# An adjacency matrix kept by strips of edges, or by tiles of nodes

### Which function is being tuned?

```python
Wh = h @ W + b
sim = dot(Wh[row], Wh[col]) / max(|Wh[row]| * |Wh[col]|, EPS)      # one value per edge
base = adj_v * softplus(deg_coeff[0] * deg_v + deg_coeff[1]) * (row != col)
prop_pos = segment_sum(base * relu(sim) * Wh[col], row)             # row = src, col = dst
prop_neg = segment_sum(base * -relu(-sim) * Wh[col], row)
out = scale * (coeff[0] * prop_pos + coeff[1] * prop_neg + coeff[2] * Wh)
```

### What was edited?

The adjacency becomes one matrix of target nodes by source nodes in HBM. Each strip is stored at the row of its first node (read into a register from a small table), where it overlaps the strip before. So that the overlapping store holds all that the earlier one held, the column of the node that two strips share is carried on: VectorE copies it out of the finished strip and into column 0 of the next. The dense stage then works by pairs of 128-node tiles, 25 pairs (the last with one tile) instead of 28 pairs of strips, and uses `unit_t` and `skip` directly: the table of `Wh` rows, its stores and loads, and the copies of unit vectors go. The tables for bases and seams are prepared ahead of the loops.

```diff
-PAIRS = GROUPS // 2
+PAIRS = -(-NT // 2)
...
+                sp.dma_start(coming[0:ROWS - 4, :], starts).then_inc(s_first, 16)
+                sp.dma_start(coming[ROWS - 4:ROWS - 2, :], A["dst"][full:full + 1].partition_broadcast(2)).then_inc(s_first, 16)
...
+                link(dve.tensor_scalar(off_i[R, 2 * HT + 1:2 * HT + 2], coming_f[R, 1:2], float(STRIP - 1), 0.0, ALU.min, ALU.max))
...
+                link(dve.memset(bases[:, :], NPAD))
+                dve.wait_ge(s_offl, 32)
+                starts = firsts.ap().rearrange("o (g k) -> o g k", k=4)[:, :, 1]
+                dve.tensor_copy(bases[0:1, 1:G0 + 1], starts[:, 0:G0])
+                link(dve.tensor_copy(bases[0:1, G0 + 2:], starts[:, G0:]))
...
                     def store(slot, k):
+                        at = nc.values_load(bases[0:1, slot:slot + 1] if isinstance(slot, int) else bases[0:1, bass.ds(slot, 1)], engines=[SP], min_val=0, max_val=NPAD, skip_runtime_bounds_check_because="the windows were checked")
...
-                            sp.dma_start(adj.ap()[bass.ds(slot, 1), :, a * P:b * P].rearrange("o w n -> (o w) n"), turned[j][:, 0:(b - a) * P]).then_inc(s_stored[j], 16)
+                            sp.dma_start(adj.ap()[bass.ds(at, STRIP), a * P:b * P], turned[j][:, 0:(b - a) * P]).then_inc(s_stored[j], 16)
...
                             if s % SPG == 0:
                                 take(dve, s_zeroed[st])
+                                take(dve, v)
+                                dve.tensor_copy(strip[st][:, :, 0:1].rearrange("p h w -> p (h w)"), seam[:, :]).then_inc(v, 1)
...
                                 if s % SPG == SPG - 1 and k == HT - 1:
+                                    _, (coming,) = nc.values_load_multi_w_load_instructions(offs[0:1, bass.ds(i * (sept_it * 8) + (s + sept0) * 8 + HT, 1)], engines=[DVE], min_val=0, max_val=STRIP - 1, skip_runtime_bounds_check_because="the windows were checked")
+                                    take(dve, v)
+                                    dve.tensor_copy(seam[:, :], strip[st][:, :, bass.ds(coming, 1)].rearrange("p h w -> p (h w)")).then_inc(v, 1)
                                     take(dve, v)
...
-            READY = [(P * hi - 352) // 224 + 1 for hi in BOUNDS[1:-1]] + [PAIRS]
+            READY = [hi // 2 for hi in BOUNDS[1:-1]] + [PAIRS]
...
-            STEPS = ["back", "ln", "std", "ln2", "xt0", "xk0", "xt1", "xk1", "wh", "skip", "store", "nrm", "unit", "ut0", "uk0", "ut1", "uk1", "win", "load"]
+            STEPS = ["back", "ln", "std", "ln2", "xt0", "xk0", "xt1", "xk1", "wh", "skip", "nrm", "unit", "ut0", "uk0", "ut1", "uk1"]
...
-                        slot = 2 * p + (1 if 2 * p < G0 else 2)
-                        sp.dma_start(adj_b[u % NA], adj.ap()[slot:slot + 2, :, b * SB:(b + 1) * SB].rearrange("g w n -> w g n")).then_inc(s_adj[u % NA], 16)
+                        m = halves(p)
+                        sp.dma_start(adj_b[u % NA][:, 0:m, :], adj.ap()[2 * p * P:(2 * p + m) * P, b * SB:(b + 1) * SB].rearrange("(g w) n -> w g n", g=m)).then_inc(s_adj[u % NA], 16)
...
-                    sp.dma_start(wh_rows.ap().rearrange("(p n) f -> p (n f)", p=P), unit_t[:, 0:NGPAD // P * F]).then_inc(s_wz, 16)
...
-                                    sp.dma_start(wh_g[:, g:g + 1, :], wh_rows.ap()[bass.ds(at, STRIP), :].rearrange("p (o f) -> p o f", o=1)).then_inc(s_whg[c], 16)
...
-                        for h in range(2):
-                            last = pe.matmul(ps_c[u % 2][:, h, 0:SB], unit_g[h * F:(h + 1) * F, p, :], unit_t[h * F:(h + 1) * F, b * SB:(b + 1) * SB], start=True, stop=True)
+                        for h in range(halves(p)):
+                            last = pe.matmul(ps_c[u % 2][:, h, 0:SB], unit_t[h * F:(h + 1) * F, (2 * p + h) * P:(2 * p + h + 1) * P], unit_t[h * F:(h + 1) * F, b * SB:(b + 1) * SB], start=True, stop=True)
...
-                                if c == 0 and half == 0:
-                                    act.wait_ge(s_wz, 16)
...
-                                    act.activation(unit_g[h * F:(h + 1) * F, p, :], unit_t[h * F:(h + 1) * F, bass.ds(at, STRIP)], ACT.Copy).then_inc(s_win, 1)
...
-                    dve.memset(unit_t[:, :], 0.0).then_inc(s_zero, 1)
```

More of the change, by code:

```diff
@@ L43 @@
 GROUPS = ROWS // 2
-NGPAD = NPAD + P
+ADJ_ROWS = NPAD + P
 LOOPS = 7
@@ L127, in build @@
         firsts = sb("firsts", [1, 2 * ROWS], I32)
+        bases = sb("bases", [1, GROUPS + 2], I32)
+        seam = sb("seam", [P, NT])
         flags = sb("flags", [1, 2], I32)
@@ L137, in build @@
         firsts_d = nc.dram_tensor("firsts_d", [ROWS, 2], I32)
-        adj = nc.dram_tensor("adj", [GROUPS + 2, P, NPAD], F32)
-        wh_rows = nc.dram_tensor("wh_rows", [NGPAD, F], F32)
+        adj = nc.dram_tensor("adj", [ADJ_ROWS, NPAD], F32)
         sums = [[nc.dram_tensor(f"sums{l}_{k}", [TAB, F], F32) for k in range(BT)] for l in range(3)]
@@ L172, in build @@
             off_i = sb("off_i", [P, 16], I32, s1)
-            bad = sb("bad", [P, 8], F32, s1)
+            bad = sb("bad", [P, 10], F32, s1)
+            coming = sb("coming", [P, 1], I32, s1)
+            coming_f = sb("coming_f", [P, 2], F32, s1)
             turn = sb("turn", [P, 2, NA, P], F32, s1)
@@ L200, in _ @@
                     sp.dma_start(dst[0:TAILROW, :], src[0:TAILROW * ROWLEN].rearrange("(p n) -> p n", n=ROWLEN)).then_inc(s_rows, 16)
-                sp.wait_ge(s_pad, 6)
+                sp.wait_ge(s_pad, 8)
                 sp.dma_start(x_sb[0:LAST, NT - 1, :], A["x"][(NT - 1) * P:NODES, :]).then_inc(s_x, 16)
@@ L205, in _ @@
                     sp.dma_start(dst[FULLROWS:ROWS, 0:TAIL], src[FULLROWS * ROWLEN:EDGES].rearrange("(p n) -> p n", p=1)).then_inc(s_rows, 16)
-                full = (GROUPS - 1) * 2 * ROWLEN
-                sp.dma_start(first[0:ROWS - 2, 1:2], A["dst"][0:full].rearrange("(g n) -> g n", n=2 * ROWLEN)[:, 0:1]
-                             .rearrange("g (a o) -> g a o", a=1).to_broadcast([GROUPS - 1, 2, 1])).then_inc(s_first, 16)
+                group = 2 * ROWLEN
+                full = (GROUPS - 1) * group
+                starts = A["dst"][group:full].rearrange("(g n) -> g n", n=group)[:, 0:1].rearrange("g (a o) -> g a o", a=1).to_broadcast([GROUPS - 2, 2, 1])
+                sp.dma_start(first[2:ROWS - 2, 1:2], starts).then_inc(s_first, 16)
                 sp.dma_start(first[ROWS - 2:ROWS, 1:2], A["dst"][full:full + 1].partition_broadcast(2)).then_inc(s_first, 16)
+                sp.dma_start(coming[0:ROWS - 4, :], starts).then_inc(s_first, 16)
+                sp.dma_start(coming[ROWS - 4:ROWS - 2, :], A["dst"][full:full + 1].partition_broadcast(2)).then_inc(s_first, 16)
                 sp.wait_ge(s_off, 1)
@@ L305, in _ @@
                 dve.memset(row[TAILROW:ROWS, A_BASE, :], 0.0).then_inc(s_pad, 1)
+                dve.memset(first[:, :], 0).then_inc(s_pad, 1)
+                dve.memset(coming[:, :], NPAD - 1).then_inc(s_pad, 1)
+                dve.memset(seam[:, :], 0.0)
                 for w in (w0, w1, w2):
@@ L331, in _ @@
                 dve.wait_ge(s_rows, 240)
-                dve.wait_ge(s_first, 32)
+                dve.wait_ge(s_first, 64)
                 R = slice(0, ROWS)
@@ L337, in _ @@
                 link(dve.tensor_copy(first[R, 0:1], raw_d[R, 0:1]))
+                dve.tensor_copy(coming_f[R, 0:1], coming[R, :])
                 link(dve.tensor_copy(first_f[R, :], first[R, :]))
+                link(dve.tensor_tensor(coming_f[R, 1:2], coming_f[R, 0:1], first_f[R, 1:2], ALU.subtract))
                 link(dve.tensor_scalar(off_f[R, 0, :], raw_d[R, :].rearrange("p (j q) -> p j q", q=P)[:, :, 0], first_f[R, 1:2], float(STRIP - TWIN), ALU.subtract, ALU.min))
@@ L355, in _ @@
                 dve.tensor_reduce(bad[R, 3:4], key, AX.X, ALU.min)
+                dve.tensor_reduce(bad[R, 8:9], raw_d[R, :], AX.X, ALU.max)
                 link(dve.tensor_reduce(bad[R, 4:5], off_f[R, 0, :], AX.X, ALU.min))
+                dve.tensor_scalar(bad[R, 8:9], bad[R, 8:9], coming_f[R, 0:1], None, ALU.is_gt)
+                dve.tensor_scalar(bad[R, 9:10], coming_f[R, 1:2], float(STRIP - 1), None, ALU.is_gt)
                 dve.tensor_scalar(bad[R, 0:1], bad[R, 0:1], float(WIN - 1), None, ALU.is_gt)
@@ L361, in _ @@
                 link(dve.tensor_scalar(bad[R, 5:6], bad[R, 5:6], float(SLOPE_ROW * (-1 - NPAD)), None, ALU.is_lt))
+                link(dve.tensor_tensor(bad[R, 8:9], bad[R, 8:9], bad[R, 9:10], ALU.add))
+                link(dve.tensor_tensor(bad[R, 6:7], bad[R, 6:7], bad[R, 8:9], ALU.add))
                 dve.tensor_reduce(bad[R, 7:8], bad[R, 0:7], AX.X, ALU.add).then_inc(s_bad, 1)
@@ L1004, in last_rows @@
             first_row, n_rows = R1, ROWS - R1
-            before = [0] + READY[:-1]
             units, visits, first_of = [], [], []
@@ L1029, in last_rows @@
             chain = [(c, step) for c in range(NC) for step in STEPS if SIZE[c] > 4 or step not in ("xt1", "xk1", "ut1", "uk1")]
```

(49 more changed lines are left out.)

### Where does the old version spend its time?

The page is one execution under the profiler, slowest core; times in us unless marked ns, Lnnn a source line. Parts: engine busy times, 40 slices in busy tenths (PEclk is TensorE's granted clock), DMA queues, the critical chain, the costliest instruction groups (busy, mean ns, idle before and its releaser), DMA issues. The chain is left out here.

```text
span 4619.6 us, 63969 instructions
## 1 busy us (share of the span) xinstructions
PE 3172.9 (69%) x16327; PEld 1886.6 (41%) x16327; DVE 3106.5 (67%) x5197; ACT 1595.1 (35%) x3323; POOL 3216.3 (70%) x3214
## 2 busy tenths in 40 slices
PE   4577677767776777776555656555467878777897
PEld 3344445544454444544344434444232323323232
DVE  6776777767777677775545555555367877777787
ACT  3422323223232232323512112122244545555543
POOL 0577777777777777776377777777576777777464
PEclk7898988888888888888778777787689999999998
DMA  2333333333333333333322222222345656555675
GB/s 64 122 93 90 98 89 95 96 90 98 89 98 92 92 96 90 99 94 90 109 66 79 66 70 76 66 77 72 98 129 148 174 158 169 163 158 162 164 209 160
DMA packets 355351, 502.09 MB, mean 109 GB/s; under 512 B 93175, under 2 KB 215032, under 8 KB 354857
## 3 DMA queue, kind: packets, MB, share of 16 engines
q1 hardware_dynamic: 251737, 394.52, 26.2%
q0 software_dynamic: 100352, 102.96, 11.9%
q10 hardware_dynamic: 2896, 0.59, 0.1%
HBM read 290.63 MB, written 207.16 MB: 108 GB/s over the span
## 5 line engine op out<-in xcount | busy, mean ns | idle before, releaser
L834 POOL DMA_INDIRECT frows<-messages,fidx x2352 | 2292.8, 975 | 829.9 <-issue 669.6
L914 PE MATMUL fps_b<-hot_key,hot_lo 128*128 128x343 f32 x3136 | 1245.6, 504 | 415.9 <-PEq L70 409.7
L973 DVE TENSOR_TENSOR strip<-strip,fps_b 128x343 f32 x1568 | 788.9, 503 | 547.5 <-DVEq L70 532.5
L849 ACT ACTIVATE turned<-fps_t 128x512 f32<-128x512 f32 (+1 forms) x754 | 431.9, 573 | 1762.3 <-ACTq L70 1757.6
L904 PE MATMUL fps_sum<-hot,frows 128*64 128x80 f32 x4704 | 547.1, 300 | 599.9 <-PEq L70 599.9
L1173 POOL DMA_INDIRECT lrows<-messages,lidx x784 | 744.6, 950 | 287.9 <-issue 221.6
L914 PEld LDWEIGHTS fps_b<-hot_key,hot_lo 128*128 128x128 f32 x3136 | 542.5, 207 | 745.1 <-issue 697.6
L904 PEld LDWEIGHTS fps_sum<-hot,frows 128*64 128x64 f32 x4704 | 518.5, 193 | 692.3 <-issue 692.3
L943 DVE TENSOR_SCALAR hot_key<-iota_f,edge 128x343 f32<-128x343 f32 x1574 | 753.6, 479 | 0.2
L1362 ACT ACTIVATE pos<-l_c,coeff 128x896 f32<-128x896 f32 x392 | 394.6, 1007 | 550.1 <-PE l_c L1234 549.0
L1234 PE MATMUL l_c<-unit_t,unit_g 64*128 64x448 f32 x1568 | 428.0, 621 | 121.0 <-DVE acc L1162 74.3
(11 more groups left out here) (196 smaller groups left out, 1908.3 us busy)
## 6 DMA issues: line engine op xcount, KB each, us to landing
adj<-turned SPq DMA_DIRECT2D x696, 256.0 KB
edge<-adj SPq DMA_DIRECT2D x294, 448.0 KB
adj_x<-adj SPq DMA_DIRECT2D x98, 448.0 KB
frows<-messages,fidx POOLq DMA_INDIRECT x2352, 2.4
messages<-msg SPq DMA_DIRECT2D x14, 1120.0 KB, 4.6
lrows<-messages,lidx POOLq DMA_INDIRECT x784
adj<-turned SPq DMA_DIRECT2D x58, 64.0 KB
wh_g<-wh_rows SPq DMA_DIRECT2D x56, 32.0 KB, 2.0
```

The costliest lines, as they stand in the source:

```text
L834: pool.indirect_dma_start(rows[:, q, k, :], None, tab_l[l].ap(), bass.IndirectOffsetOnAxis(ap=idx[:, q, k:k + 1], axis=0)).then_inc(s_got[ ...
L849: act.activation(turned[j][:, 0:(b - a) * P], ps_t[j][:, 0:(b - a) * P], ACT.Copy).then_inc(s_t_free, 1)
L914: pe.matmul(ps_b[n % KB][:, 0:NT * TWIN], hot_lo[:, s % 2, k, :], hot_key[:, n % KB, :], start=True, stop=True).then_inc(s_b, 1)
L973: dve.tensor_tensor(part, part, ps_b[n % KB][:, 0:NT * TWIN].rearrange("p (h w) -> p h w", w=TWIN), ALU.add).then_inc(v, 1)
```

### How long did it take before?

| | |
|---|---|
| time, median of 3 | 4614.43 us (4612.69 to 4618.04) |
| the profiled execution's span | 4619.6 us |
| TensorE matmul busy | 3172.9 us (69%) |
| VectorE busy | 3106.5 us (67%) |
| ScalarE busy | 1595.1 us (35%) |
| GpSimd busy | 3216.3 us (70%) |

### What was predicted before the run?

The dense stage was taken as bound by GpSimd's gathers, then by TensorE for the units left behind them. 4614 - 77 + 12 - 10 + 5 gave about 4544 us, range 4505 to 4585; faster 0.91, same 0.03, slower 0.06.

### Faster or slower?

Run time went down by 0.74%.

| | before | after |
|---|---|---|
| median | 4613.82 us (4612.69 to 4618.04) | 4582.46 us (4581.17 to 4584.65) |
| ratio, 95% interval | | 0.9926 (0.9913 to 0.9939) |
| span of the profiled execution | 4619.6 us | 4578.1 us |

The change makes the kernel 31 us faster.

The account below looks back on a forecast made before the run.

Parts of the forecast that it names:

- units beside the gathers are worth nothing: Dense stage: units leaving the gathering stretch are worth little; units leaving the end are worth their full time.
- 259 units beside the gather and 91 behind it: Dense stage: about 259 units run beside the gather, about 91 stay behind it instead of 116, 14 of them halves.
- 25 units fewer, 60 us at 2.4 us each: Behind the dense stage's gathers: 25 fewer units, four matmuls each at about 0.6 us, save 60 us.
- 14 half units, 17 us: Behind the dense stage's gathers: 14 units being only halves saves another 17 us.
- 12 us lost because short visits hide the output's layer norm less: End of the dense stage: last visits become so short that output normalization hides less well, taking back some 12 us.
- 10 us from the tables and copies that go: Tables, ScalarE strip copies and the clearing at the start keep the gather waiting a little; removing them saves 10 us.
- 5 us for the seam and the preparation: Sparse stage: seam copies, register load and preparation, 1 to 2 us a strip, mostly hidden in VectorE's waits; 5 us stay.
- The strongest way to the slower side: Sparse stage: VectorE sets the pace, 56 strips at 2 us add 112 us, giving 4650 us; slower had chance 0.06.

### Why was the prediction right or wrong?

**The main cause is the number of units behind the gathers.** With 350 units and not 392, 91 of them and not 116 are left when the last gather has gone, and the stretch behind it takes 281.6 us and not 324.1 us. With the 392 units put back into the new kernel, and nothing else, that stretch took 328.0 us and the kernel 4623.83 us, no faster than before the change; the gathering stretch stayed at 981.8 us, so units beside the gathers are worth nothing, as forecast. The forecast counted 259 units beside the gather and 91 behind it; the trace has just these. It named the right place and the right sign, but of its 70 us only 31 us came (41.5 us between the profiled executions). The two steps that failed outright, the half units and the seam, are 31 us of that; the other misses offset each other in part. Step by step:

- **25 units fewer, 60 us at 2.4 us each: mis-sized, 51.5 us.** The price was four times a mean matmul duration of 0.6 us. Four matmuls are the cosines of a unit alone, and they overlap: the row with that mean has 112.1 us of busy time for 432 of them, 1.04 us a unit. From start to start a unit takes 0.95 us for its cosines and 0.90 us for its product, which the price left out. Two errors against each other brought 2.4 us near the truth; that is luck. With the output's layer norm left out of both kernels, so that TensorE sets the pace in both, the new kernel saved 20.2, 27.4 and 3.9 us in the three parts of this stretch (the rest of the chunk before the last; the short visits, in which 13 of the 14 blocks get the few units of the last chunk; the last block): 51.5 us, 2.06 us a unit.
- **14 half units, 17 us: this step failed.** A half unit costs TensorE as much as a whole one: its two cosine matmuls took 0.94 us to the next start, the four of a whole unit 0.95 us, since the two halves lie on different rows of the array and run side by side. The product took 0.90 us for either. So the 51.5 us above are the 25 units'.
- **12 us lost because short visits hide the output's layer norm less: near in size, by another way.** The norm held TensorE up by 2.3 us for each output chunk in both kernels, so it was not hidden less. What is new is the clock: it fell to the lower level at or just behind such stops in the new kernel (0.75 granted over four chunks, 1.00 before the change), and these chunks took 15.0 to 16.3 us and not 13.0 us, 10 us in all. Without the norm the clock was 1.00 in both kernels, and the three parts, which gave 41.0 us with the norm, gave 51.5 us. That the short visits are the reason is not shown: with the 392 units put back, and the visits as long as before the change, TensorE stopped for 3.5 us and the clock was 0.87. Why the stops of the kernel before, 1.9 and 0.5 us in each chunk, left the clock alone stays open.
- **10 us from the tables and copies that go: mis-sized, 18 us.** The gathering stretch went from 999.4 us to 981.2 us; with the table work alone put back it took 998.0 us and the kernel 4599.84 us. Two stops of GpSimd, 7.7 and 8.4 us, were most of it. (The forecast's "seam tables" are the table of `Wh` rows; the seam is new.)
- **5 us for the seam and the preparation: this step failed.** The parts ahead of the dense stage took 19.2 us more: 4.9 us before the first gather (a later transfer, and 2 us for one more reduction), 9.1 us in layer 0's gathers, 5.2 us from there to the dense stage. Without the seam copies layer 0's gathers took 13.6 us less and the kernel 4559.61 us, 23 us less; but a kernel with every seam copy made twice came out 8 us faster than the one with single copies, so only layer 0's share is safely theirs. The forecast took 1 to 2 us a strip on VectorE, for which it had no row, and 294 us of VectorE waiting for gathered rows as room to hide them in. The two copies of a strip took 0.21 us each. The 294 us were over both layers; layer 0, where 42 of the 56 strips are built, had 57.8 us of it between 200 and 2150 us, and 18.6 us with the copies. The cost came on another engine: as longer gathers on GpSimd.

How the seam copies lengthen the gathers of layer 0 is settled in part. GpSimd does not wait more; single gathers last longer, and all of the growth lies on gathers that overlap VectorE's weighting of gathered rows, which reads two operands from SBUF. Added up from the instruction records of all eight traces, for the gathers that start between 200 and 2150 us:

| gathers' time above 0.944 us each | three traces without seam copies | five traces with them |
|---|---|---|
| overlapping the weighting (156 to 181 gathers) | 32 to 36 us | 43 to 51 us |
| all others | 21 to 23 us | 21 to 23 us |

The timeline of the kernel after has such a pair:

```profile
431.87 2.09 POOL L856 DMA_INDIRECT frows<-messages,fidx  x1 [0.30 <-issue]
431.97 1.08 DVE L1015 TENSOR_TENSOR frows<-frows,edge 128x896 f32<-128x896 f32 x1
```

This gather lasted 2.09 us and not 0.94 us, about the weighting's 1.08 us longer. That the copies shift the weightings against the gathers is a reading of these rows, not something a run has isolated. That VectorE's time as such is the price is refuted: with the copies made twice layer 0 took 2025.6 us, as with single ones. Whether the register load for each strip has a part was not tried.

The Trainium skill, SBUF — State Buffer, Who interferes with whom, says of the ports that VectorE shares with GpSimd that a VectorE instruction with two inputs in SBUF contends with a GpSimd instruction that reads SBUF, and that whichever starts later is held up until the first has ended. The 2.09 us gather agrees in its size, but not in the order, as its record starts 0.10 us ahead of the weighting's. The same section infers that a `tensor_tensor` does not hold up the descriptors of DMAs that GpSimd issues; these gathers are such DMAs, and by the table above they lasted longer beside one, so here the measurement decides.

The strongest way to the slower side, 112 us of seam copies in the chain between strips, did not come: taking the copies out gave 23 us back, about a fifth of that.

### What carries over to other kernels?

Price a unit of work by the distance between starts in the trace, not by the sum of its instructions' durations, and look at whether the part that is left out ran beside another: half of a pair whose two parts run side by side on the array is no cheaper than the pair (0.94 and 0.95 us here). Taking work from a stretch can cost TensorE's clock where it then waits for another engine (0.75 granted here, where it had been 1.00), so ask what fills the time that becomes free. A total of idle time can hide new work only in the stage where both lie: split it by stage before it is spent, and look for the cost of the new work on the other engines too, as here the copies on VectorE cost longer gathers on GpSimd.

### What did the runs show of the hardware?

- Granted clock of TensorE: 1.00 over four output chunks with TensorE busy for 58.85 of 69 us (kernel before), and 0.75 in the same stretch of the kernel after (busy for 56.69 of 62 us), where it fell at or just behind stops of 2.3 us; the same four cosine matmuls took 1.02 us before the fall and 1.86 us behind it.
- Cosines of one half of a pair (64 rows of the array) and of both halves took the same time to the next start, 0.94 and 0.95 us; their products took 0.90 us each.
- A gather's issue on GpSimd took 0.94 us in the middle, but 2.09 us beside a VectorE instruction with two operands in SBUF, and up to 2.25 us in layer 0, without any wait that the profile names. Of the 67 us by which the gathers between 200 and 2150 us were longer than that in the kernel after, 45 us fell on the 168 that overlap such an instruction.
